# A constant in the rows' last column for query bias and key sums, and VectorE's next maxima and subtractions between a matrix's steps

### Which function is being tuned?

```python
def _L0_attn_ref(x, Wq, bq, Wk, bk, Wv, bv, Wo, bo):    # x is the layernormed input, 4 x 2048 x 256, 16 heads of 16
    s = (d_head ** 0.5) ** (-0.25)
    q = _split_heads(x @ Wq + bq)
    v = _split_heads(x @ Wv + bv)
    q = jax.nn.softmax(q, axis=-1) * s                  # within a head's 16 numbers
    k = jax.nn.softmax(q, axis=-2) * s                  # over the 2048 rows
    ctx = jnp.einsum('bhnd,bhne->bhde', k, v)
    attn = jnp.einsum('bhnd,bhde->bhne', q, ctx)
    ...
    return attn @ Wo + bo

x = x + 0.5 * _L0_ffn_ref(_layernorm(x, axis=-1), ...)  # top 2 of 8 experts, capacity 1280 rows each
x = x + _L0_attn_ref(_layernorm(x, axis=-1), ...)
x = x + 0.5 * _L0_ffn_ref(_layernorm(x, axis=-1), ...)
```

### What was edited?

The last of the rows' 256 columns no longer holds the row's value in the high half but a constant (`XSCALE`), and zero in the low half. A normed row sums to nearly zero, so that its last value is minus the sum of the others; Wq's and Wv's last row is therefore subtracted from all their rows, once. Wq's last row then holds the bias, and the last row of the products holds the keys' column sums. The bias matmuls and the key-sum matmuls go; two fp32 matmuls of one column each, at each matrix, bring that row of the products onto the partitions. On VectorE, the next quad's two maxima and two subtractions stand between a matrix's steps, and the division (`soften`) before its second product.

```diff
             def attention_constants():
-                bs.mark(dve.memset(bq16[:, :], 0.0))
-                bs.step(dve.memset(bq_one[:, :], 0.0))
+                dve.wait_ge(s_atw, 16 * 6)
+                bs.step(dve.tensor_tensor(wq32[:, :, :], wq32[:, :, :], bc(wq_last[:, :], 1, KD), sub))
+                bs.step(dve.scalar_tensor_tensor(wq32[:, KD - 1, :], bq_b[:, :], ident[:, P - 1:P], wq32[:, KD - 1, :],
+                                                 mult, add))
+                bs.mark(dve.memset(rows[:, :, :, D - 1:D], XSCALE))
+                bs.mark(dve.memset(rows[:, :, :, 2 * D - 1:2 * D], 0.0))
+                bs.mark(dve.tensor_tensor(wv32[:, :, :], wv32[:, :, :], bc(wv_last[:, :], 1, KD), sub))
...
-                act.activation(at_rows[j][:, :, 0:D], xn[:, r, :, :], ACT.Copy).then_inc(at.hi, 1)
+                act.activation(at_rows[j][:, :, 0:D - 1], xn[:, r, :, 0:D - 1], ACT.Copy).then_inc(at.hi, 1)
...
-                    pool.tensor_tensor(at_rows[j][:, part, D:2 * D], xn[:, j % 2, part, :], at_rows[j][:, part, 0:D],
-                                       sub).then_inc(at.lo, 1)
+                    pool.tensor_tensor(at_rows[j][:, part, D:2 * D - 1], xn[:, j % 2, part, 0:D - 1],
+                                       at_rows[j][:, part, 0:D - 1], sub).then_inc(at.lo, 1)
...
             ffn(sems[0], 0, nothing)
-            act.activation(wq16[:, 0, :, :], wq32[:, :, :], ACT.Copy, scale=rws[:, 1:2])
-            act.activation(bq_part[:, 0], bq32[:, :], ACT.Copy, scale=rws[0:2, 1:2]).then_inc(s_boota, 1)
+            act.wait_ge(s_boot, 9)
+            act.activation(wq16[:, 0, :, :], wq32[:, :, :], ACT.Copy, scale=rws[:, 1:2]).then_inc(s_boota, 1)
...
+            def head_max(b, j, k):
+                part = slice(k * 2 * H, (k + 1) * 2 * H)
+                dve.wait_ge(at.q, 2 * (QUADS * b + j) + k + 1)
+                ch.mark(dve.tensor_reduce(qmax[:, part], by_head(bank[2 + k][:, :]), AX.X, ALU.max))
...
+            def less_max(b, j, k):
...
+                i = dve.tensor_tensor(heads_of(j)[:, part], by_head(bank[2 + k][:, :]), bc(qmax[:, part], 2, DH), sub)
...
             def m2_sums(m):
-                dve.wait_ge(at.gt, QUADS * (m + 1))
-                ch.step(dve.reciprocal(zr[:, :], bank[5][:, 0:KD]))
-                ch.mark(dve.tensor_scalar(zr[:, :], zr[:, :], HS, None, mult))
+                dve.wait_ge(at.ctx, m + 1)
+                ch.step(dve.tensor_scalar(zr[:, :], bank[5][:, 0:KD], 1.0 / HS, None, mult))
+                ch.mark(dve.reciprocal(zr[:, :], zr[:, :]))
...
-                    if now:
+                    if now and not (m is not None and j == 1):
                         center(*now)
...
-                    if chain:
-                        m2_sums(m)
                     if far and not first:
                         stats(*far)
-                    if chain:
-                        m2_ctx(m)
                     if done and j == 1:
                         finish(done[0], 0)
                     if now:
                         sum_heads(*now)
                     if chain:
-                        m2_out(m)
-                        m2_top(m)
+                        m2_sums(m)
+                        m2_ctx(m)
                     if now:
                         soften(*now)
                     if chain:
+                        m2_out(m)
+                        head_max(*turned, 0)
+                        m2_top(m)
+                        head_max(*turned, 1)
                         m2_scale(m)
+                        less_max(*turned, 0)
                         m2_lo(m)
+                        less_max(*turned, 1)
...
             def queries(b, j, k):
...
-                    i = pe.matmul(bank[2 + k][:, t * D:(t + 1) * D], bq_one[:, :], bq16[:, :], start=False, stop=True)
...
             def keys(b, j):
...
-                        for a in range(2):
-                            i = pe.matmul(bank[5][:, m:m + 1], ekrow[:, j % 2, t, a * D + m * P:a * D + (m + 1) * P],
-                                          ones[:, :], start=(j == t == m == a == 0),
-                                          stop=(j == QUADS - 1 and t == G4 - 1 and m == KD - 1 and a == 1))
...
             def m2_ctx(m):
                 pe.wait_ge(at.gt_out, m + 1)
                 pe.wait_ge(at.x2, 2 * QUADS * m - 1 + 2)
+                for n in range(KD):
+                    pe.matmul(bank[5][:, n:n + 1], gt_s[:, KD - 1, n * P:(n + 1) * P], ident[:, P - 1:P], start=True, stop=True)
```

More of the change, by code:

```diff
@@ L196, in macaron_block @@
         wq16 = sb("wq16", [P, 2, KD, D], f16)
-        bq32 = sb("bq32", [2, D], f32)
-        bq_part = kT[0:2, KD * P:KD * P + D].bitcast(f16).rearrange("p (a d) -> p a d", a=2)
-        bq16 = sb("bq16", [P, D], f16)
+        bq_b = sb("bq_b", [P, D], f32)
         bq_max = sb("bq_max", [2, 1], f32)
-        bq_one = sb("bq_one", [P, P], f16)
+        wq_last = sb("wq_last", [P, D], f32)
+        wv_last = sb("wv_last", [P, D], f32)
         bo_b = sb("bo_b", [P, D], f32)
@@ L205, in macaron_block @@
         sel_h = sb("sel_h", [P, P // DH], f32)
-        ones = sb("ones", [P, 1], f16)
         qb = gat[:, :, :].rearrange("p s c -> p (s c)")[:, 0:4 * G4 * D].bitcast(f32).rearrange(
@@ L599, in _ @@
             sp.dma_start(wq32[:, :, :], wq.rearrange("(k p) d -> p k d", p=P)).then_inc(s_rwld, 16)
-            sp.dma_start(bq32[:, :], bq.unsqueeze(0).to_broadcast([2, D])).then_inc(s_rwld, 16)
+            sp.dma_start(bq_b[:, :], bq.unsqueeze(0).to_broadcast([P, D])).then_inc(s_rwld, 16)
             def store_rows(S, i):
@@ L693, in _ @@
                              (wo32[:, :, :], wo.rearrange("(k p) d -> p k d", p=P)),
-                             (bo_b[:, :], bo.unsqueeze(0).to_broadcast([P, D]))):
+                             (bo_b[:, :], bo.unsqueeze(0).to_broadcast([P, D])),
+                             (wq_last[:, :], wq[D - 1:D, :].to_broadcast([P, D])),
+                             (wv_last[:, :], wv[D - 1:D, :].to_broadcast([P, D]))):
                 sp.dma_start(dst, src).then_inc(s_atw, 16)
@@ L921, in norm_x @@
                         act.wait_ge(at.xn, n + 1)
-                        act.activation(at_rows[j][:, part, 0:D], xn[:, r, part, :], ACT.Copy).then_inc(at.hi, 1)
+                        act.activation(at_rows[j][:, part, 0:D - 1], xn[:, r, part, 0:D - 1], ACT.Copy).then_inc(at.hi, 1)
             def norm_hi(b, j):
@@ L1005, in _ @@
                                       apply_absolute_value=True))
-            bx.step(dve.tensor_reduce(bq_max[:, :], bq32[:, :], AX.X, ALU.max, apply_absolute_value=True))
+            bx.step(dve.tensor_reduce(bq_max[:, :], bq_b[0:2, :], AX.X, ALU.max, apply_absolute_value=True))
             bx.step(dve.tensor_tensor(rwa[0:2, 1:2], rwa[0:2, 1:2], bq_max[:, :], ALU.max))
@@ L1424, in attention_start @@
                 attention_constants()
-                dve.wait_ge(s_atw, 16 * 4)
                 for k in range(KD):
@@ L1472, in heads_of @@
                 return qb[:, j % 2].rearrange("p t (h d) -> p (t h) d", d=DH)
+            def head_max(b, j, k):
[3 more added lines that the diff above has]
+            def less_max(b, j, k):
+                part = slice(k * 2 * H, (k + 1) * 2 * H)
+                ch.wait()
+                wait_for(dve, at.qlo, QUADS * b + j - 1)
+                i = dve.tensor_tensor(heads_of(j)[:, part], by_head(bank[2 + k][:, :]), bc(qmax[:, part], 2, DH), sub)
+                if k == 1:
+                    i.then_inc(at.cent, 1)
             def center(b, j):
-                q, q3 = QUADS * b + j, heads_of(j)
-                part = [slice(k * 2 * H, (k + 1) * 2 * H) for k in range(2)]
                 for k in range(2):
[L1479 to L1482, removed]
+                    head_max(b, j, k)
                 for k in range(2):
-                    i = dve.tensor_tensor(q3[:, part[k]], by_head(bank[2 + k][:, :]), bc(qmax[:, part[k]], 2, DH), sub)
-                i.then_inc(at.cent, 1)
+                    less_max(b, j, k)
             def sum_heads(b, j):
@@ L1525, in m2_sums @@
             def m2_sums(m):
-                dve.wait_ge(at.gt, QUADS * (m + 1))
-                ch.step(dve.reciprocal(zr[:, :], bank[5][:, 0:KD]))
-                ch.mark(dve.tensor_scalar(zr[:, :], zr[:, :], HS, None, mult))
+                dve.wait_ge(at.ctx, m + 1)
+                ch.step(dve.tensor_scalar(zr[:, :], bank[5][:, 0:KD], 1.0 / HS, None, mult))
+                ch.mark(dve.reciprocal(zr[:, :], zr[:, :]))
             def body(b, steps):
                 for j in steps:
-                    far, _, _, now, _, done = quads(b, j)
+                    far, _, turned, now, _, done = quads(b, j)
                     m = b - 1 if in_batches(b - 1) else None
@@ L1578, in attention_end @@
                     finish(B - 2, QUADS - 1)
-                if n == 4:
+                if n == 5:
                     m2_sums(B - 1)
@@ L1791, in queries @@
```

(13 more changed lines are left out.)

### Where does the old version spend its time?

The page is one execution under the profiler, slowest core; times in us unless marked ns, Lnnn a source line. Parts: engine busy times, 40 slices in busy tenths (PEclk is TensorE's granted clock), DMA queues, the critical chain, the costliest instruction groups (busy, mean ns, idle before and its releaser), DMA issues.

```text
span 1720.9 us, 36158 instructions
## 1 busy us (share of the span) xinstructions
PE 1577.8 (92%) x12981; PEld 1098.1 (64%) x12981; DVE 1114.2 (65%) x2384; ACT 842.7 (49%) x1368; POOL 744.6 (43%) x627
## 2 busy tenths in 40 slices
PE   5659999999999999986899855999999999999997
PEld 4535758485766667564788753575858576666756
DVE  8888585857576665526898887746465555546451
ACT  5645444444444443526676664544444444444452
POOL 7513534343443425037676651443434344342503
PEclk9999999999999999997999855999999999999999
DMA  8764726353443525038786560562525343342502
GB/s 271 252 179 124 141 53 123 65 124 66 104 77 93 87 83 91 7 45 193 159 159 155 180 200 14 130 129 61 113 69 113 65 100 74 91 85 80 87 6 32
DMA packets 277626, 184.31 MB, mean 107 GB/s; under 512 B 176426, under 2 KB 264244, under 8 KB 277556
## 3 DMA queue, kind: packets, MB, share of 16 engines
q1 hardware_dynamic: 246836, 140.76, 30.5%
q0 software_dynamic: 30720, 42.62, 16.3%
HBM read 91.04 MB, written 55.06 MB: 85 GB/s over the span
## 4 chain that ended last, share of the span: by engine, by line
PE 81%; DVE 8%; ACT 4%; issue 3%; DMA 2%; POOL 2%; SPq 0%; DVEq 0%; ACTq 0%; POOLq 0%
PE bank L1735 48%; PE bank L1747 24%; PE bank L1682 1%; PE bank L1714 1%; ACT xt L797 1%; PE bank L1791 1%; DMA w_u<-rows 1%; PE bank L1803 1%; PE bank L1625 1%; DVE xn L1090 1%; DVE bank L356 1%; POOL rows L557 1%; DVE xn L1224 1%; ACT xn L917 1%; PE bank L1721 1%
## 5 line engine op out<-in xcount | busy, mean ns | idle before, releaser
L1346 DVE SCALAR_TENSOR_TENSOR unit_buf<-bank,sc_cur,xn 128x512 f32<-128x512 f32 (+1 forms) x384 | 253.5, 660 | 366.6 <-PE bank L1735 342.7
L1735 PE MATMUL bank<-xT,rows 128*128 128x512 f16 (+1 forms) x2304 | 477.9, 344 | 1.3 <-ACT xT L904 1.3
L1735 PE MATMUL bank<-xT,w_u 128*128 128x512 f16 (+1 forms) x2304 | 478.2, 344 | 0.0
L848 ACT ACTIVATE xn<-bank,sc_cur 128x512 f32<-128x512 f32 (+1 forms) x384 | 235.8, 614 | 399.7 <-PE bank L1735 383.4
L1747 PE MATMUL bank<-w_d,xs 128*128 128x256 f16 x3840 | 423.4, 273 | 0.0
L1747 PEld LDWEIGHTS bank<-w_d,xs 128*128 128x128 f16 x3840 | 374.6, 98 | 47.1
L1735 PEld LDWEIGHTS bank<-xT,w_u 128*128 128x128 f16 x2304 | 225.1, 98 | 190.2
L1735 PEld LDWEIGHTS bank<-xT,rows 128*128 128x128 f16 x2304 | 216.2, 97 | 162.9 <-DVE w_u L1069 2.3
L495 POOL DMA_INDIRECT gat<-rows_d,id_next x160 | 168.7, 1054 | 262.6 <-issue 201.5
L1352 DVE TENSOR_TENSOR xs<-unit_buf,xs 128x512 f16<-128x512 f32 (+1 forms) x384 | 227.6, 593 | 1.6
L854 ACT ACTIVATE xs<-unit_buf 128x512 f16<-128x512 f32 (+1 forms) x384 | 211.6, 551 | 30.3 <-DVE unit_buf L1346 30.3
(11 more groups left out here) (242 smaller groups left out, 1640.7 us busy)
## 6 DMA issues: line engine op xcount, KB each, us to landing
rows_d<-rows SPq DMA_DIRECT2D x32, 512.0 KB, 4.2
raw_gu<-in_L_ffn_wg SPq DMA_DIRECT2D x16, 1024.0 KB, 6.5
raw_gu<-in_L_ffn_wu SPq DMA_DIRECT2D x16, 1024.0 KB
raw_d<-in_L_ffn_wd SPq DMA_DIRECT2D x16, 1024.0 KB, 5.4
x_d<-xs SPq DMA_DIRECT2D x1, 8192.0 KB, 33.9
out_x<-xs SPq DMA_DIRECT2D x16, 512.0 KB, 3.6
xs<-in_L_attn_x SPq DMA_DIRECT2D x7, 1024.0 KB, 7.4
xs<-x_d SPq DMA_DIRECT2D x6, 1024.0 KB, 6.5
```

The costliest lines, as they stand in the source:

```text
L848: act.activation(act_s[:, u % 2, 0:w], bank[u % 2][:, 0:w], ACT.Silu, scale=sc_cur[:, 3:4]).then_inc(S.s_ready, 1)
L1346: dve.scalar_tensor_tensor(h32[:, u % HB, 0:w], bank[2 + u % 2][:, 0:w], sc_cur[:, 4:5], act_s[:, u % 2, 0:w], mult, mult).then_inc(S.h32_ ...
L1735: mm = pe.matmul(bank[2 * m + u % 2][:, 0:wide(u)], wgu[m][:, w, k, f * P:(f + 1) * P], xT[:, a * KD + k, SPAN[c]], start=(j == 0 and k == ...
```

### How long did it take before?

| what | value |
|---|---|
| time, median of 3 runs (range) | 1721.3 us (1720.4 to 1721.46) |
| the profiled execution's own time | 1722.68 us |
| its span in the profile | 1720.9 us |
| mean granted TensorE clock | 0.961 |
| TensorE matmuls busy | 1577.8 us, 92% |
| VectorE busy | 1114.2 us, 65% |
| ScalarE busy | 842.7 us, 49% |
| GpSimd busy | 744.6 us, 43% |

### What was expected?

VectorE was taken to set the pace inside attention batches, so only its idle time could be won: 4.5 us between batches, 2 in the pipe's filling, 0.5 at the last matrix, sum 7 us, giving 1714.3 us, range 1707 to 1720.

### What happened to the run time?

New time over old: 1.0048, so close to no change.

The kernel after took 1729.43 us in the median of 9 runs (1727.61 to 1734.18), against 1721.38 us in the median of 10 runs of the kernel before (1718.59 to 1726.59). The ratio is 1.0048, with a 95% interval of 1.0035 to 1.0062: slower by 8 us. Its profiled execution took 1729.36 us with a span of 1727.6 us, and the mean granted clock fell from 0.961 to 0.958.

A forecast was written before the change was run, and what follows sets the result against it.

The forecast's parts named there:

- VectorE sets the pace inside a batch: Attention stage: VectorE's head sums start 8.46 us apart with nothing idle shown between; its work per four tiles stays unchanged.
- TensorE's lighter load buys little there: Attention stage: removing 64 bias and 256 key-sum matmuls, groups busy 19.0 and 24.5 us, returns little time.
- the next quad's maxima and subtractions fill VectorE's idle time: Three steps between attention batches: filling VectorE's waits returns 1.5 us each, 4.5 us, of 3.67 us idle in 40.
- shorter matmul runs give 2 us while the pipe fills: Filling of the attention pipe: first queries and keys lie on the chain, so shorter TensorE runs give 2 us.
- The last matrix: Last matrix of the attention stage: an estimated gain of 0.5 us.
- the new constants cost nothing: Making the new constants: done while the first rows are stored and read back, so no time is added.
- the strongest way to the slower side: Attention stage: TensorE idle about a fifth, granted clock falls, matmuls lengthen, about 1728 us; slower had chance 0.08.

### Why was the prediction wrong?

The prediction was 1714.3 us, 7 us faster; the kernel became 8 us slower, 1729.4 against 1721.4 us.

The main cause is VectorE's new order at a matrix's steps, and more than half of what it cost in the whole change came by way of TensorE's clock. Of the 6.7 us between the traces of before and after, 4.9 lie between the first and the third matrix. With the constant column and the old order that stretch took 81.4 us against 80.8 before; with the new order added it took 85.7. Ten unused matmuls in TensorE's new idle time brought it to 82.7 us, and the kernel from 1729.4 to 1726.7 us.

The path is this. The new order makes the context's copy only after the head sums, which wait for ScalarE's exponential. In the whole change TensorE stands idle 2.36 us for this copy instead of 0.83, and then runs at a granted clock of 0.50 for a while. With the new order alone, and all of TensorE's old matmuls, it is 2.82 us; the next query matmuls take 213 ns each instead of 108, and the kernel took 1734.8 us, 13.0 above the kernel before. The ten unused matmuls kept the clock there at 1.00, and the time was 1727.4 us. The Trainium skill, in "TensorE: Matmul & The Clock Gate", section "Back-to-back issue gap", gives the gap between the starts of two matmuls of N columns as N/1.2 ns at half clock. For 256 columns that is an estimate of 213 ns, and the trace agrees.

The rest belongs to the constant column. With the old order it cost 4.4 us by itself, of which the load of the bias at the start is some 1.2 to 2 us. The two halves of the change don't add up: 13.0 and 4.4 us alone, 8.0 together. The traces give a hint. At full clock, with the gap filled, the stretch between the matrices took 85.2 us with the old bias and key-sum matmuls and 82.7 without. So under the new order a lighter TensorE did buy time, which it didn't under the old one; why was not isolated.

Point by point:

- That VectorE sets the pace inside a batch, and that TensorE's lighter load buys little there, was right for the old order only, as the 81.4 us against 80.8 and the 82.7 against 85.2 show. How much lighter it becomes was over-read: the prediction took the busy times of the bias and key-sum matmuls, 19.0 and 24.5 us, as time of TensorE. They overlap their neighbours, and only about 13.4 us go by the trace's start times.
- That the next quad's maxima and subtractions fill VectorE's idle time, 1.5 us back at each of three steps, is the step that failed. It counted VectorE's waits in the old order, 0.99 us for the key sums and 0.79 for the matrix's high half, and not those that the new order makes. The old order put the matrix's first steps in the time in which ScalarE makes the exponential; behind the head sums they leave 1.2 to 2.5 us idle there. The maxima come before TensorE has the queries, 0.4 to 1.2 us each. Instead of 3 us gained, the two batches lost 4.9, of which 3.0 came back with the clock held up and 0.7 are there with the old order too; the remaining 1.2 go to the waits. Making the context's copy early again, with the rest of the new order kept, left that stretch at 85.8 us in its trace: the idle time moved to the matrix's maximum, 1.98 us.
- That shorter matmul runs give 2 us while the pipe fills was right in kind and too large, as far as one trace each tells: with the column alone this part took 80.3 us instead of 81.2. With the whole change it took 82.8.
- The last matrix was to give 0.5 us. From the third matrix to the fourth the kernel after takes 41.1 us against 41.9, so this much came.
- That the new constants cost nothing overlooked the first load. The bias goes to 128 partitions instead of 2, VectorE waits 3.7 instead of 1.8 us for it, and all behind it shifts: the first expert stage ended 1.2 us later. With the first load on two partitions again the first router matmul came at 19.4 us instead of 21.0; the whole kernel took 1728.9 us, 6.8 above its kernel before instead of 8.0, which is not clear of the measurement's uncertainty. That making the constants later on costs nothing is not contradicted by any trace.
- The clock was named as the strongest way to the slower side, with about 1728 us, and slower had a chance of 0.08 only. The granted clock of 1.00 was read as if it had room; TensorE was busy 37.9 of 40 us there, and both halves of the change open idle time in it. That 1728 came so near to 1729.4 is in part luck: the reason given was a fifth of the stage idle for lack of the matmuls taken out, which only the over-read 43.5 us of a stage of some 200 would give. Taking them out with the old order lowered the clock only a little, to 0.96 from 840 to 960 us, while the new order lowered it to 0.93 with every old matmul in place.

What stays open: the column alone is 4.4 us slower, and its trace puts 1.6 us behind the third matrix, where the last products are made and the next expert stage's routing begins. No run isolated it. How the waits left in the order at full clock divide between the exponential, the queries and the last products wasn't separated either.

### What carries over to other kernels?

Where two engines are both almost full, an operation taken off the one that doesn't set the pace need not be a gain, and the idle time that it leaves can cost clock. Matmuls overlap, so what one costs is read from the starts of its neighbours and not from its group's busy time. Before steps of a chain between two engines are moved in a fixed program order, look up what ran in each old wait: work that stood there for free, such as the copy another engine needs while the exponential is made, is delayed when a step that waits for a third engine is put ahead of it. A wider load in the first microseconds, for data needed much later, shifts what follows when the first instruction waits for all loads together; load what the start needs, and the rest later.

### What did the runs show of the hardware?

Idle stretches of 2.36 and 2.82 us ahead of a matrix's product were followed by a granted clock of 0.50 (from 888 to 889 us in the kernel after, from 883.4 to 886.6 us with the new order alone), yet in the column alone 2.33 us of idle time ahead of queries left them at full rate. This row of its TensorE timeline has 24 queries in 2.79 us:

```profile
864.46 2.79 PE L1789 MATMUL bank<-wq,xt 128*128 128x256 f16 x24 [2.33 <-DMA xt<-rows]
```

With the copy made early, 2.39 us of idle time at the same place were followed by 24 queries in 4.29 us. And at the first matrix of the column alone, a wait of 0.85 us stood ahead of a product that ran at 0.50 (840.1 to 842.0 us). So the length of the one gap doesn't tell what the clock will do. Unused matmuls made the kernel faster: ten in each of three gaps, about 2.3 us of TensorE's time each, saved 3 us in one kernel and, by the medians, 7.7 us in the other.
